# A transformer block on one core: the first band of the shared feed-forward placed among the last attention tiles' work, the router one band later

## What was changed

Stage B's loops end earlier: at turn `NBATCH + 1` on PE, `NBATCH + 3` on ACT and DVE. What was left in them is written out by hand, mixed with the eight chunks of band 0:

- PE: chunks 0, 1; project(35); gate(33); chunks 2, 3; token_T(34); chunks 4, 5; gate(34); token_T(35); chunks 6, 7; gate(35); then the wait for all logits, and the down matmuls of band 0.
- ACT: silus 0 to 3; the copy of tile 34; silus 4, 5; the copy of tile 35; silus 6, 7; the router's Exp; the other silus.
- DVE: products 0, 1; add_x(35); logits_out(33); row_stats(35); products 2 to 5; logits_out(34); products 6, 7; logits_out(35); two router steps; the adds of band 0; then band 1 with the first chain (pace 3), band 2 with the second (pace 4).
- SP: load_x(0) and load_x(1) are issued after tile_out(31), once two stores of each third of xt_dram have landed; then tile_out(32), a wait for all of `values`, the load of c_x2 for band 0, tile_out(33) to (35), and the wait for all stores.
- The waits for `r_totc` and `c_h`, and the two `count_pairs`, move from bands 0 and 1 to bands 1 and 2. DVE's waits for the stores go.

```diff
@@ sync
+            for c in range(3):
+                sp.wait_ge(b_xTst[c], 32)
+                sp.wait_ge(b_x2st[c], 16)
             load_x(0)
             load_x(1)
+            tile_out(NT - 4)
+            sp.wait_ge(b_V, 4 * NBATCH)
+            load_x2(0)
+            for m in range(NT - 3, NT):
+                tile_out(m)
+            for c in range(3):
+                sp.wait_ge(b_x2st[c], 16 * NB)
+                sp.wait_ge(b_xn2st[c], 16 * NB)
+                sp.wait_ge(b_xTst[c], 16 * NB)
@@ scalar
-            for n in range(NB):
-                silus(n)
+            silus(0, 4)
+            xn2T_out(NT - 2)
+            silus(4, 6)
+            xn2T_out(NT - 1)
+            silus(6, 8)
+            act.wait_ge(r_sub, 1)
+            nc.scalar.activation(rt[1][:], rt[0][:], ACT.Exp).then_inc(r_exp, 1)
+            silus(8, 8 * NB)
@@ vector
+            chunk(0)
+            chunk(1)
+            add_x(NT - 1)
+            logits_out(NT - 3)
+            row_stats(NT - 1)
+            for q in range(2, 6):
+                chunk(q)
+            logits_out(NT - 2)
+            chunk(6)
+            chunk(7)
+            logits_out(NT - 1)
             dve.wait_ge(b_lg, NT)
-            for c in range(3):
-                dve.wait_ge(b_x2st[c], 16 * NB)
-                dve.wait_ge(b_xn2st[c], 16 * NB)
-                dve.wait_ge(b_xTst[c], 16 * NB)
             route = scores_to_pairs()
             take(route, 2)
-            band(0, route, 3)
-            band(1, pairs_to_rows(), 4)
-            for n in range(2, NB):
+            add_z(0)
+            band(1, route, 3)
+            band(2, pairs_to_rows(), 4)
+            for n in range(3, NB):
                 band(n)
@@ tensor
+            pe.wait_ge(c_w, 80)
+            two_chunks(0, 0)
+            project(NT - 1)
+            gate(NT - 3)
+            two_chunks(0, 2)
+            token_T(NT - 2)
+            two_chunks(0, 4)
+            gate(NT - 2)
+            token_T(NT - 1)
+            two_chunks(0, 6)
+            gate(NT - 1)
             pe.wait_ge(b_lg, NT)
-            pe.wait_ge(c_w, 80)
-            band(0)
-            pe.wait_ge(r_m, 1)
-            pe.wait_ge(c_z, 3)
-            count_pairs(1, r_tot)
+            pe.wait_ge(b_xT, NT)
+            down(0)
             for n in range(1, NB):
-                band(n)
+                for m in range(0, 8, 2):
+                    if n == 2 and m == 2:
+                        pe.wait_ge(r_totc, 1)
+                        count_pairs(0, r_rank)
+                    two_chunks(n, m)
+                down(n)
+                if n == 1:
+                    pe.wait_ge(r_m, 1)
+                    pe.wait_ge(c_z, 6)
+                    count_pairs(1, r_tot)
```

More of the change, by code:

```diff
@@ L420, in _ @@
                     tile_out(m - 4)
-            for m in range(NT - 4, NT):
-                tile_out(m)
-            sp.wait_ge(b_lg, NT)
-            for c in range(3):
-                sp.wait_ge(b_x2st[c], 16 * NB)
-                sp.wait_ge(b_xn2st[c], 16 * NB)
-                sp.wait_ge(b_xTst[c], 16 * NB)
             def load_x(n):
@@ L445, in load_w13, with load_x2, c_band @@
                 sp.dma_start(w13r[:, j % RING, 2, :], w13b[:, ds(e, 1), :].squeeze(1)).then_inc(d_up[j % RING], 16)
-            def c_band(n):
-                sp.wait_ge(c_acc, 48 * n)
+            def load_x2(n):
                 for s in range(3):
                     sp.dma_start(c_x2[:, s, :], patch(acc_dram, n, s, D)).then_inc(c_x2ld, 16)
+            def c_band(n):
+                if n:
+                    sp.wait_ge(c_acc, 48 * n)
+                    load_x2(n)
                 if n == NB - 1:
@@ L663, in probsT_out, with xn2T_out @@
                 nc.scalar.copy(probsT[0:CHUNK[1], batch % 2, half, :], ps[0:CHUNK[1], 4 + half, :]).then_inc(b_TcA, 1)
-            def xT_out(m):
+            def xn2T_out(m):
                 act.wait_ge(b_xTps, m + 1)
@@ L669, in xT_out @@
                 nc.scalar.copy(xn2T[:, m % 3, :, :], ps[0:96, 7, 0:256]).then_inc(b_xT, 1)
-            for turn in range(NBATCH + 11):
+            for turn in range(NBATCH + 3):
                 if turn < NBATCH:
@@ L678, in _, with silus @@
                 if turn % 3 == 2 and 0 <= turn // 3 - 3 < NT:
[L679 to L685, removed]
+                    xn2T_out(turn // 3 - 3)
+            def silus(lo, hi):
+                for q in range(lo, hi):
                     act.wait_ge(c_a, q + 1)
@@ L944, in take, with chunk, add_z @@
                     step(ins)
[L947 to L955, removed]
+            def chunk(q):
+                dve.wait_ge(c_silu, q + 1)
+                dve.wait_ge(c_b, q + 1)
+                v.tensor_tensor(s_h[:, q % 8, :], s_sg[:, q % 2, :], ps[:, 2 * (q % 3) + 1, 0:BAND],
+                                ALU.mult).then_inc(c_h, 1)
+            def add_z(n):
                 for s in range(3):
@@ L960, in band @@
                     v.tensor_tensor(c_x2[:, s, :], ps[:, 6 + w % 2, 0:D], c_x2[:, s, :], ALU.add).then_inc(c_z, 1)
+            def band(n, route=(), pace=0):
+                for m in range(8):
+                    chunk(8 * n + m)
+                    take(route, pace)
+                take(route, 99)
+                add_z(n)
+            chunk(0)
[9 more added lines that the diff above has]
+            logits_out(NT - 1)
             dve.wait_ge(b_lg, NT)
-            for c in range(3):
-                dve.wait_ge(b_x2st[c], 16 * NB)
-                dve.wait_ge(b_xn2st[c], 16 * NB)
-                dve.wait_ge(b_xTst[c], 16 * NB)
             route = scores_to_pairs()
             take(route, 2)
-            band(0, route, 3)
-            band(1, pairs_to_rows(), 4)
-            for n in range(2, NB):
+            add_z(0)
+            band(1, route, 3)
+            band(2, pairs_to_rows(), 4)
+            for n in range(3, NB):
                 band(n)
@@ L1158, in _ @@
             scores(0)
-            for turn in range(NBATCH + 11):
+            for turn in range(NBATCH + 1):
                 t, k = turn // 3, turn % 3
@@ L1211, in chunk_rest, with two_chunks, down @@
                 part(n, m, 0, hi).then_inc(c_a, 1)
[L1213 to L1222, removed]
+            def two_chunks(n, m):
+                if m == 0:
+                    pe.wait_ge(c_xld[n % 2], 48 * (n // 2) + 48)
+                chunk_two_thirds(n, m)
+                chunk_two_thirds(n, m + 1)
+                chunk_rest(n, m)
+                chunk_rest(n, m + 1)
+            def down(n):
                 for s in range(3):
@@ L1226, in band @@
                         pe.wait_ge(c_z, w - 1)
-                    if n == 1 and s == 0:
+                    if n == 2 and s == 0:
                         pe.wait_ge(c_h, 8 * n + 4)
```

## The program it belongs to

```python
x = x + attention(_ln_c(x))            # 7x7 neighbourhood attention, 12 heads, 16 registers
t = tokens(x)                          # T = 4608 tokens of D = 192
xf = _ln_t(t)
scores = softmax(xf @ gate_w.T)        # the router: 16 experts
topw, topi = top_k(scores, 2)
y = sum over the 2 experts e of  topw * ((silu(xf @ w1[e].T) * (xf @ w3[e].T)) @ w2[e].T)
z = (silu(xf @ sw1.T) * (xf @ sw3.T)) @ sw2.T      # the shared feed-forward, 1024 wide
out = t + y + z
```

## Baseline

| | us |
|---|---|
| median of 3 runs | 1215.55 |
| lowest, highest | 1208.58, 1224.61 |
| the profiled execution | 1212.77 |
| its span, first to last instruction | 1210.9 |
| mean granted TensorE clock | 0.974 of full |

### Its profile

The page is one execution under the profiler, slowest core; times in us unless marked ns, Lnnn a source line. Parts: engine busy times, 40 slices in busy tenths (PEclk is TensorE's granted clock), DMA queues, the critical chain, the costliest instruction groups (busy, mean ns, idle before and its releaser), DMA issues. The chain is left out here.

```text
span 1210.9 us, 34287 instructions
## 1 busy us (share of the span) xinstructions
PE 1104.8 (91%) x13078; PEld 891.3 (74%) x13078; DVE 493.0 (41%) x1248; ACT 419.3 (35%) x949; POOL 492.5 (41%) x746
## 2 busy tenths in 40 slices
PE   2799889999999996989999999999999999999990
PEld 2566566777776774656677677799999999999990
DVE  2344377777777775562222222222222222222220
ACT  0234477777777774111111111122222222222210
POOL 2101235545545543016665100055545555555542
PEclk9899799999999998999999999999999999999995
DMA  2353423333333333012222412488888888888854
GB/s 71 104 179 98 137 74 122 111 118 123 109 118 122 110 118 87 22 33 60 60 64 83 125 60 66 160 222 230 217 222 221 217 226 213 224 218 223 217 138 130
DMA packets 111172, 164.98 MB, mean 136 GB/s; under 512 B 14984, under 2 KB 84312, under 8 KB 110824
## 3 DMA queue, kind: packets, MB, share of 16 engines
q1 hardware_dynamic: 91960, 142.68, 37.4%
q0 software_dynamic: 19056, 20.14, 10.6%
HBM read 130.91 MB, written 35.34 MB: 137 GB/s over the span
## 5 line engine op out<-in xcount | busy, mean ns | idle before, releaser
L603 POOL DMA_INDIRECT acc_dram<-ys,lists x87 | 137.6, 1582 | 282.0 <-DVE ys L989 142.2
L656 ACT ACTIVATE probs<-ps,nmax 128x212 f32<-128x212 f32 x432 | 165.6, 434 | 89.1 <-DVE nmax L788 86.4
L982 DVE TENSOR_TENSOR m_h<-m_sg,ps 128x512 f32<-128x512 f32 x87 | 59.9, 688 | 288.6 <-ACT m_sg L702 288.6
L1267 PE MATMUL ps<-xa,w13r 128*128 128x128 f32 x1392 | 169.7, 275 | 0.3 <-ACT xa L696 0.3
L1267 PEld LDWEIGHTS ps<-xa,w13r 128*128 128x128 f32 x1392 | 162.3, 192 | 0.5 <-issue 0.5
L1186 PE MATMUL ps<-c_x,sw13a_sb 64*128 64x384 f32 x768 | 145.7, 491 | 8.8 <-DVE s_h L952 4.5
L788 DVE TENSOR_REDUCE nmax<-ps 128x1 f32<-128x212 f32 x324 | 126.4, 446 | 56.1 <-PE ps L1092 56.0
L1283 PE MATMUL ps<-w_sb,m_h 128*128 x696 | 136.4, 339 | 0.0
L689 ACT ACTIVATE s_sg<-ps 128x384 f32<-128x384 f32 x96 | 47.1, 491 | 241.4 <-PE ps L1186 237.1
L1105 PE MATMUL ps<-ident_sb,probs 128*98 128x128 f32 x864 | 117.9, 280 | 12.9 <-ACT probsT L663 12.2
L702 ACT ACTIVATE m_sg<-ps 128x512 f32<-128x512 f32 x87 | 52.0, 597 | 219.1 <-PE ps L1272 209.1
(11 more groups left out here) (121 smaller groups left out, 1326.7 us busy)
## 6 DMA issues: line engine op xcount, KB each, us to landing
w13r<-in_w13a SPq DMA_DIRECT2D x87, 512.0 KB
w13r<-in_w13b SPq DMA_DIRECT2D x87, 256.0 KB
vst<-v_dram SPq DMA_DIRECT2D x144, 147.0 KB
v_dram<-a_v SPq DMA_DIRECT2D x12, 576.0 KB, 3.4
w_sb<-in_w SPq DMA_DIRECT2D x8, 768.0 KB, 5.9
xn_dram<-xn SPq DMA_DIRECT2D x36, 128.0 KB
a_x<-in_x SPq DMA_DIRECT2D x12, 288.0 KB, 3.9
x_p<-in_x SPq DMA_DIRECT2D x36, 96.0 KB
```

The source lines that it names most:

```text
L603: nc.gpsimd.indirect_dma_start(acc_dram, bass.IndirectOffsetOnAxis(ap=lists[:, j, 0:1], axis=0), ys[:, j % V8, :], None, compute_op=ALU.ad ...
L656: nc.scalar.activation(probs[:, batch % 2, r, :], ps[:, r, 0:NKEY], ACT.Exp, bias=nmax[:, batch % 2, r:r + 1]).then_inc(b_exp, 1)
L1267: mm(ps[:, g + k, 128 * f:128 * (f + 1)], w13r[:, j % RING, k, 128 * f:128 * (f + 1)], xa[:, j % 2, 0:128], start=f == 0, stop=False, skip ...
```

## Timing with the edit

The kernel now needs 1.1% less time.

| us | before | after |
|---|---|---|
| median of 6 runs | 1212.26 | 1200.47 |
| lowest | 1206.20 | 1198.14 |
| the profiled execution | 1212.77 | 1200.95 |
| its span | 1210.9 | 1199.2 |

The ratio after to before is 0.989, with a 95% interval of 0.985 to 0.992: about 1.1% faster, 12 us, well within 2%. Two of the six runs after (1217 and 1221) and the highest before are slow runs, which stand in the medians but not in the ratio.

The account below looks back on a forecast made before the run. PE was taken as the bound, starved at the seam; 470.1 + 2.87 + 23.68 + 1.2 + 28.0 + 28.94 = 554.8 against 566.95, 12.1 us less, giving 1200.7 or 1203.4; forecast 1202.5, range 1195 to 1212.

Parts of the forecast that it names:

- from 470.1 to band 1: PE from just after gate(32) to band 1: small work 2.87, band 0 23.68 and a stall of 1.2 us.
- PE bounds, and keeps what it gains: Whole kernel: PE sets the end, so the 12.1 us gained by band 3 should reach the end.
- The seam is the one place where PE starves: Between 470 and 490 us, before band 0: PE busy only 4.43 and 5.74 us of 10, clock 0.73 and 0.59.
- Small work, 2.87 us: PE, mixed into band 0: one project at 0.85, two transposes at 0.26 and three gates at 0.5 us.
- Band 0 at 23.68 us beside it: PE's band 0 takes its plain length of 23.68 us, with 3.87 us for two chunks, if nothing holds it.
- The foot: End of band 0's chunks: down(0) waits for DVE's last logits copy, a PE stall of 1.2 us (0 to 2.4).
- The load of c_x is early enough: Before chunks 0 and 1: c_x stands by about 464, 6 us early, so PE loses nothing.
- The clock, 2.04 us: Band 1: without the old low-clock start it loses 2.04 us, from 30.06 to 28.0; lower end of gain 0.
- Moved table loads, nothing: ACT: one table load becomes three of 1.28 us each, all under cover; without cover two would cost 2.6 us.
- A later router, nothing: Router ends 11.6 us later, but POOL keeps about 94 us of slack before its first add: no cost.
- The rival with the slow clock: Mixed band 0 stays at low clock, losing about 15.4 us: 5 to 6 us slower, near 1221; chance 0.03.

Follow-up runs that it names:

- the router in the gaps: Kernel after with DVE's router steps placed so that PE never waits, and the last logits copy ahead of product 7: 0.981 of before, median 1188.65 us.
- the foot kernel: Kernel after with DVE's last logits copy ahead of product 7: 84.99 us on PE from gate(32) to band 3, against 85.47; span 1197.9 us.
- The late-load kernel: Kernel after with SP issuing the loads of c_x after the stores of tile 33: 0.997 of the kernel before (0.993 to 1.002).
- the early load alone: Kernel before with only SP's two loads of c_x issued after the store of tile 31, nothing mixed: 0.996 of before (0.992 to 1.001).
- the project-first kernel: Kernel after with project(35) and gate(33) ahead of chunks 0 and 1 on PE, DVE in the same order; run twice: 1200.05 and 1212.68 us.

## Looking back

### Why the prediction was right

It was right in sign, size and place: 1202.5 forecast, 1200.47 measured, and 12.1 us against 11.7 in the profiles. The 2 us between the first two say little, as the kernel before itself came out 3.3 us lower over six runs than over the three that the forecast started from.

| term, us | predicted | measured |
|---|---|---|
| from 470.1 to band 1 (2.87 + 23.68 + 1.2) | 27.75 | 27.99 |
| band 1 | 28.0 | 28.09 |
| band 2 | 28.94 | 28.94 |
| start of band 3 | 554.8 | 555.18 |
| experts' first transposes | 768 | 768.19 |

- **PE bounds, and keeps what it gains.** Shown: 11.70 us at band 3 and at the experts alike.
- **The seam is the one place where PE starves.** This was wrong, and a misreading of the earlier trace rows. The slices that dip are the sixteenth, which ends near 484 us, and the eighteenth, 515 to 545 us, not neighbours. The second dip is PE's waits behind the router's steps. The sum has them (bands 1 and 2 at 28.0 and 28.94), so the forecast didn't suffer. But such waits are the 8.6 us that the router in the gaps won back.
- **Small work, 2.87 us.** A transpose between chunks took 0.36 (479.50 to 479.86), not 0.26, a project 0.76, not 0.85, and a gate 0.44 and 0.46. Single deviations of 0.1.
- **Band 0 at 23.68 us beside it.** Under-sized by 0.6. Two chunks between pieces of small work took 4.07 us (475.43 to 479.50), not 3.87. That the total came out within 0.24 us is partly luck, since the foot was over-sized.
- **The foot.** 0.74 us of idle time, within the 0 to 2.4 given. From gate(35) to down(0) it is 1.36 us, where the sum had 0.5 + 1.2. That DVE's order makes most of it is shown by the foot kernel.
- **The load of c_x is early enough.** PE didn't wait. The late-load kernel shows that this margin carries nearly all of the gain. There the load landed in 3.0 us, where I had counted 2.2. In the kernel after, the third DMA had been issued by 460.57, 9.6 us before PE began band 0, so it didn't matter.
- **The clock, 2.04 us.** The gain is there (full clock in both windows). The size is a single run's. Band 0's start after a wait cost 2.0 us before, 3.2 with the early load alone, and 2.9 with late c_x.
- **Moved table loads, nothing.** Shown by their rows. With the cover nearly gone, two of them cost PE 0.37 us a band.
- **A later router, nothing.** Shown alone (1.001 of before), and up to the start of the experts for three more bands.
- **The rival with the slow clock** was rightly held small. The late-load kernel began the mixed band at the low clock and came back to full within it. The reason I gave rested on the gaps being short (0.84 and 1.27 us had no effect), and the project-first kernel shows how much hangs on that: a gap of 2.45 us in the new order brought the clock down in both runs, though not for the whole band. The rival's own sum was short as well: 15.4 + 3.2 - 12.1 is 6.5 us, not 5 to 6, and the half of the down part that it names, 4 us at full pace, isn't in it. The order in which chunks 0 and 1 stand ahead of project(35) is worth 4.0 to 5.4 us, not the 2.5 of the gap.

What stays open: why the experts' stage takes from 425 to 438 us in profiles of kernels that leave it alone. It is a larger effect than most compared here, and no run was aimed at it. The traces do show where it lies. From PE's first transposes to its last group of matmuls, seven of the thirteen profiles took 397.5 us, and none of them had PE wait for a gather after the start. The other six, before and after among them (399.1 and 399.3), took up to 406.2, with PE or its weight loads waiting for gathers (`xg`). The rest is the tail behind PE's last matmul, POOL's last adds and the store of the output: 24.5 to 31.7 us. Why gathers and adds come late in some runs isn't known.

### What to carry to other kernels

Where the bounding engine idles at a seam because single tiles pass through other engines, independent work of the next stage can fill it, if its inputs are loaded early enough and its in-order queue holds nothing that the loads themselves wait for. Put the filler in front of the wait, not behind it: here the gap cost clock as well as itself. And before a side chain is moved, look at where its steps stand in a shared engine's order. Moving the router cost nothing, while placing its steps in the gaps of DVE gave another 8.6 us on PE.

### What the runs showed of the hardware

- The low clock after a gap was no fixed charge. With the same kernel and the same gap of 2.45 us, on two chips, one run had the project behind the gap at 1.62 us and lost 2.9 us to the clock, the other had it at 0.89 us, fell later and lost 1.5. The Trainium skill says as much of the ramp's length (TensorE: Matmul & The Clock Gate, "What's actually happening": it varies from run to run). The two traces agree, for the moment of the fall too, as far as one run on each chip can show it.
- Band 0, started sooner behind the tail's gaps, ran more of its work slowly: 3.15 us of clock loss from 481.26, against 2.04 from 484.27. This is one run each, and not shown as cause and effect.
- A mixed band that started at the low clock was back at full pace by its first project (483.28), 6.9 us after its start.
- A switch of ACT's table and back took 2.83 us from the end of one Silu to the start of the next, an Exp of 0.22 us included.
- Stages that PE bounds repeated to the hundredth of a microsecond between two runs of one kernel (85.47 and 298.48 us). The stage with indirect DMAs differed by 5.9 and 12.1 us between two runs of one kernel, and by up to 12.7 us over all.
